# Block-diagonal key and query operands of a delta-rule kernel: masked copies on ScalarE replaced by transfers into buffers zeroed once

### Which function is being tuned?

```python
def delta_rule(q, k, v, beta):          # q, k, v: SiLU of a short causal convolution; q, k L2-normalised per head
    q = q * dk ** (-0.5)
    def step(S, inp):
        q_t, k_t, v_t, b_t = inp
        v_new = (v_t - einsum('bhd,bhdm->bhm', k_t, S)) * b_t[..., None]
        S = S + einsum('bhd,bhm->bhdm', k_t, v_new)
        return (S, einsum('bhd,bhdm->bhm', q_t, S))
    S, o = lax.scan(step, S0, (q, k, v, beta))
    return o
# attention(x): y = cond(x, cond_8); q, k, v from y @ W.T; beta = sigmoid(y @ Wb.T)
#   o = delta_rule(...); o = o * rsqrt(mean(o * o) + eps) * o_norm_w; return o @ Wo.T
x = x + attention(cond(x, cond_8))
x = x + spikes(square(relu(map(x, cond_8) @ W_fc.T)) @ W_proj.T)    # 5 steps, mean of the spikes
```

### What does the change do?

Both operands get two buffers, used by windows in turn, with the head in front of the channel block. They are zeroed once at the start, keys by VectorE and queries by GpSimd. From then on the sync engine fills only the parts that are not zero: eight transfers of 16 partitions x 256 elements (16 KB) per window and operand, within SBUF, in the order of a SYNC_PLAN that also holds the stores. The queries of a window now are contiguous, so their SiLU writes window by window; keys times beta and values keep four windows. Beta gets its minus sign when it is spread, so the later negative constants become positive. The residual is added into x, with a small buffer between. The `heads` pieces leave the plans of ScalarE and VectorE; nothing else in the plans moves.

```diff
-        k_heads = sb("k_heads", [P, CB, HB, B * WIN])
-        q_heads = sb("q_heads", [P, CB, HB, B * WIN])
+        k_heads = sb("k_heads", [P, 2, HB, CB * B * WIN])
+        q_heads = sb("q_heads", [P, 2, HB, CB * B * WIN])
...
+        SYNC_PLAN = """
+            keys 0, queries 0, keys 1, queries 1, keys 2, queries 2, keys 3, queries 3, keys 4, queries 4, keys 5,
+            store 0, queries 5, keys 6, store 1, queries 6, keys 7, queries 7, store 2, store 3, store 4, store 5,
+            store 6, store 7"""
...
+            def place(heads, flat, w, slot, landed):
+                for h in range(HB):
+                    rows = slice(h * D, (h + 1) * D)
+                    sp.dma_start(heads[rows, w % 2, h, :], flat[rows, slot, :, :, :].rearrange("p a b t -> p (a b t)")
+                                 ).then_inc(landed[w % 2], 16)
+
+            def place_keys(w):
+                sp.wait_ge(key_ready, chunk_of(w) + 1)
+                if w >= 2:
+                    sp.wait_ge(gram_full, w - 1)
+                else:
+                    sp.wait_ge(blank_ready, 2)
+                place(k_heads, kbT, w, w % SLOTS, k_placed)
+
+            def place_queries(w):
+                sp.wait_ge(act_ready[2], chunk_of(w) + 1)
+                if w >= 2:
+                    sp.wait_ge(score_full, w - 1)
+                place(q_heads, qT, w, w, q_placed)
...
+            pool.memset(q_heads[:, :, :, :], 0.0).then_inc(blank_ready, 1)
...
             def scale_keys(c):
                 t0, n = CHUNKS[c]
-                kb = kbT[:, :, :, t0:t0 + n].rearrange("p a b t -> p (a b) t")
                 evicted(pool, ("rs", c))
+                if (t0 + n) // WIN > SLOTS:
+                    pool.wait_ge(resid_full, (t0 + n) // WIN - SLOTS)
...
-            def first_heads(w):
-
-                dve.wait_ge(key_ready, 1)
-                for h in range(HB // 2, HB):
-                    last = dve.tensor_scalar(k_heads[:, :, h, :].rearrange("p a (b t) -> p a b t", b=B), window(kbT, w),
-                                             const["neg_head"][:, h:h + 1], None, ALU.mult)
-                last.then_inc(first_kh_ready, 1)
+            def blank(_):
+
+                dve.memset(k_heads[:, :, :, :], 0.0).then_inc(blank_ready, 1)
...
+                if i == 2:
+                    for j in range(n // WIN):
+                        here = slice(j * WIN, (j + 1) * WIN)
+                        last = act.activation(qT[:, t0 // WIN + j, :, :, :],
+                                              acc[:, i, :, 0:B * n].rearrange("p a (b t) -> p a b t", b=B)[:, :, :, here],
+                                              ACT.Silu)
...
                 freed(("bs", c), act.activation(beta_wide[:, :, 0:n], src[:, 0:CB * B * n].rearrange("p (x t) -> p x t", t=n),
-                                                ACT.Identity, scale=0.5, bias=half_col))
+                                                ACT.Identity, scale=-0.5, bias=const["minus_half"]))
...
-            def head_keys(w):
-
-                act.wait_ge(key_ready, chunk_of(w) + 1)
-                if w:
-                    act.wait_ge(gram_full, w)
-                else:
-                    act.wait_ge(const_loaded, 16)
-                for h in range(HB if w else HB // 2):
-                    last = act.activation(k_heads[:, :, h, :].rearrange("p a (b t) -> p a b t", b=B), window(kbT, w), ACT.Copy,
-                                          scale=const["neg_head"][:, h:h + 1])
-                last.then_inc(kh_ready, 1)
-
-            def head_queries(w):
+            def query_squares(w):
+
                 act.wait_ge(act_ready[2], chunk_of(w) + 1)
-                if w:
-                    act.wait_ge(score_full, w)
                 if w >= 2:
                     act.wait_ge(answer_full, w - 1)
-                for h in range(HB):
-                    last = act.activation(q_heads[:, :, h, :].rearrange("p a (b t) -> p a b t", b=B), window(qT, w), ACT.Copy,
-                                          scale=const["head"][:, h:h + 1])
-                last.then_inc(qh_ready, 1)
-                act.activation(q_sq[:, w % 2, :, :, :], window(qT, w), ACT.Square).then_inc(qsq_ready, 1)
+                act.activation(q_sq[:, w % 2, :, :, :], qT[:, w, :, :, :], ACT.Square).then_inc(qsq_ready, 1)
...
             def gram(w):
 
-                pe.wait_ge(kh_ready, w + 1)
-                if w == 0:
-                    pe.wait_ge(first_kh_ready, 1)
+                pe.wait_ge(*placed(k_placed, w))
                 if w:
                     pe.wait_ge(lower_raw, w)
                 for a in range(CB):
                     for b in range(B):
                         last = pe.matmul(banks[rows_of(b), GRAM, a * 256:(a + 1) * 256], kT[:, w, a, b, :],
-                                         k_heads[:, a, :, rows_of(b)], start=True, stop=True, skip_group_check=True)
+                                         k_heads[:, w % 2, :, a * P + b * WIN:a * P + (b + 1) * WIN], start=True, stop=True, skip_group_check=True)
```

More of the change, by code:

```diff
@@ L27 @@
 CROSSED = (0, 1, 3, 5)
-CONST_COLUMNS = {"ident": P, "head": 8, "neg_head": 8, "neg_state": 16, "neg_causal": 32, "pick": 16,
-                 "strict": 16, "half": 1, "early": 1, "member": 2}
+CONST_COLUMNS = {"ident": P, "head": 8, "own_state": 16, "causal": 32, "pick": 16,
+                 "strict": 16, "minus_half": 1, "early": 1, "member": 2}
 def spike_thresholds():
@@ L87, in build @@
     HALF = WIN // 2
+    SLOTS = 4
     def chunk_of(w):
@@ L104, in build @@
             at += n
-        ident, half_col = const["ident"], const["half"]
+        ident = const["ident"]
         col = sb("col", [P, 3 * CB * TAPS + 2 * CB + 1 + B])
@@ L139, in build @@
         k_norm = sb("k_norm", [P, CB * B, WMAX])
-        qT = sb("qT", [P, CB, B, T])
+        qT = sb("qT", [P, NW, CB, B, WIN])
         kT = sb("kT", [P, NW, CB, B, WIN])
-        kbT = sb("kbT", [P, CB, B, T])
+        kbT = sb("kbT", [P, SLOTS, CB, B, WIN])
         TILES = B * WMAX // P
@@ L149, in build @@
         key_tmp = sb("key_tmp", [P, TILES * H])
-        vT = sb("vT", [P, NW, CB, B, WIN])
-        k_heads = sb("k_heads", [P, CB, HB, B * WIN])
-        q_heads = sb("q_heads", [P, CB, HB, B * WIN])
+        vT = sb("vT", [P, SLOTS, CB, B, WIN])
+        k_heads = sb("k_heads", [P, 2, HB, CB * B * WIN])
+        q_heads = sb("q_heads", [P, 2, HB, CB * B * WIN])
         q_sq = sb("q_sq", [P, 2, CB, B, WIN])
@@ L170, in build @@
         oT = sb("oT", [P, CB, P])
-        x2T = sb("x2T", [P, CB, B, T])
+        mixed = sb("mixed", [P, 2, CB, B, WIN])
         banks = ctx.enter_context(nc.psum_tensor("banks", [P, 8, 512], F32))
@@ L185, in build @@
             "head_ready", "conv_done", "ksq_ready", "key_ready", "value_ready"))
-        (kh_ready, first_kh_ready, qh_ready, qsq_ready, gram_full, gram_ready, lower_raw) = map(sem, (
-            "kh_ready", "first_kh_ready", "qh_ready", "qsq_ready", "gram_full", "gram_ready", "lower_raw"))
+        k_placed, q_placed = [sem("k_placed0"), sem("k_placed1")], [sem("q_placed0"), sem("q_placed1")]
+        (blank_ready, qsq_ready, gram_full, gram_ready, lower_raw) = map(sem, (
+            "blank_ready", "qsq_ready", "gram_full", "gram_ready", "lower_raw"))
         (resid_full, half_ready, cross_full, resid_read) = map(sem, ("resid_full", "half_ready", "cross_full", "resid_read"))
@@ L203, in build @@
         PLAN = """
-            lora 0, y 0, k 0, lora 1, v 0, silu_k 0, q 0, beta 0, ss 0, bs 0, silu_v 0, y 1, rs 0, silu_q 0, heads 0,
-            k 1, gram 0, queries 0, silu_k 1, value 0, v 1, ss 1, q 1, beta 1, answer_state 0, lora 2, map 0, bs 1,
-            rs 1, score 0, k_tok 0, silu_v 1, silu_q 1, heads 1, cross 0, y 2, gram 1, k 2, queries 1, add_state 0,
+            lora 0, y 0, k 0, lora 1, v 0, silu_k 0, q 0, beta 0, ss 0, bs 0, silu_v 0, y 1, rs 0, silu_q 0,             k 1, gram 0, queries 0, silu_k 1, value 0, v 1, ss 1, q 1, beta 1, answer_state 0, lora 2, map 0, bs 1,
@@ L207, in build @@
+            rs 1, score 0, k_tok 0, silu_v 1, silu_q 1, cross 0, y 2, gram 1, k 2, queries 1, add_state 0,
             v 2, value 1, state 1, q 2, k_tok 1, silu_k 2, answer_own 0, score 1, ss 2, beta 2, cross 1, gram 2,
-            heads 2, lora 3, value 2, map 1, bs 2, queries 2, add_state 1, map 2, k_tok 2, silu_v 2, silu_q 2,
-            state 2, rs 2, answer_state 1, oT 0, answer_own 1, map 3, heads 3, y 3, x2 0, score 2, k 3, queries 3,
+            lora 3, value 2, map 1, bs 2, queries 2, add_state 1, map 2, k_tok 2, silu_v 2, silu_q 2,
@@ L210, in build @@
+            state 2, rs 2, answer_state 1, oT 0, answer_own 1, map 3, y 3, x2 0, score 2, k 3, queries 3,
             gram 3, v 3, q 3, add_state 2, silu_k 3, oT 1, value 3, answer_state 2, z_tok 0, k_tok 3, score 3,
-            beta 3, state 3, answer_own 2, z 0, x2 1, ss 3, heads 4, z_tok 1, cross 3, gram 4, oT 2, lora 4,
```

(77 more changed lines are left out.)

6 lines of the change are left out of this document (3 added, 3 removed).

### What does the profiler show before the change?

One profiled execution on the slowest core, in us unless ns is written; L12 is line 12 of the kernel. 1 busy time (PEld: TensorE's weight loads), 2 busy tenths in 40 slices (PEclk: granted clock), 3 DMA queues, 4 the chain that ended last, 5 costly groups with the idle time before them and its releaser, 6 DMA issues.

```text
span 287.0 us, 8338 instructions; the slowest of 8 cores (281.5 to 287.0 us)
## 1 busy us (share of the span) xinstructions
PE 232.7 (81%) x3384; PEld 190.5 (66%) x3384; DVE 209.8 (73%) x511; ACT 148.1 (52%) x361; POOL 124.6 (43%) x267
## 2 busy tenths in 40 slices
PE   0596759739869799598599999899997959997882
PEld 0485548526648496377488997687795838886772
DVE  0025449995996999928697999896899989934423
ACT  0345693564955757817284388499331526415240
POOL 0000007444178789361779811586589504015100
PEclk9996886977968999879779999999999986999999
DMA  6996000000000000000000000000000000000000
GB/s 111 358 307 232 2 2 0 2 0 2 3 2 3 0 6 0 0 2 2 5 1 2 3 2 19 5 2 22 2 2 0 21 0 22 3 2 21 18 21 18
DMA packets 3926, 8.81 MB, mean 31 GB/s; under 512 B 688, under 2 KB 2352, under 8 KB 3504
## 3 DMA queue, kind: packets, MB, share of 16 engines
q1 hardware_dynamic: 3888, 8.28, 9.4%
HBM read 7.23 MB, written 1.05 MB: 29 GB/s over the span
## 4 chain that ended last, share of the span: by engine, by line
PE 38%; DVE 30%; ACT 11%; POOL 10%; issue 7%; DMA 2%; SPq 1%; DVEq 0%; ACTq 0%; POOLq 0%
DVE prod L577 9%; DVE acc L469 7%; PE banks L1165 6%; PE banks L1176 6%; DVE u_lane L583 5%; PE banks L1087 5%; ACT k_heads L789 3%; PE banks L946 2%; ACT q_heads L800 2%; PE banks L920 2%; DMA BsT<-w_bs 2%; PE banks L1146 2%; PE banks L929 2%; ACT acc L732 2%; PE banks L1100 1%
## 5 line engine op out<-in xcount | busy, mean ns | idle before, releaser
L469 DVE SCALAR_TENSOR_TENSOR acc<-pre,col,acc 128x256 f32<-128x256 f32 (+1 forms) x90 | 48.0, 600 | 13.6 <-ACT acc L732 13.6
L577 DVE TENSOR_TENSOR prod<-lower,u_lane 128x64 f32<-128x64 f32 (+7 forms) x128 | 52.3, 448 | 0.7
L583 DVE TENSOR_REDUCE u_lane<-prod 128x16 f32<-128x64 f32 (+7 forms) x128 | 42.7, 373 | 0.0
L1165 PE MATMUL banks<-region,WfcT 128*128 128x128 f32 x256 | 32.3, 288 | 1.6 <-ACT region L864 1.6
L1165 PEld LDWEIGHTS banks<-region,WfcT 128*128 128x128 f32 x256 | 31.4, 204 | 2.2 <-issue 2.2
L1176 PE MATMUL banks<-region,WprojT 128*128 128x128 f32 x256 | 31.8, 285 | 0.0
L1176 PEld LDWEIGHTS banks<-region,WprojT 128*128 128x128 f32 x256 | 30.9, 201 | 1.2 <-issue 1.2
L946 PE MATMUL banks<-yT,WqkvT 128*128 128x256 f32 (+1 forms) x120 | 28.7, 395 | 2.3 <-ACT yT L703 1.3
L946 PEld LDWEIGHTS banks<-yT,WqkvT 128*128 128x128 f32 x120 | 22.7, 228 | 7.4 <-issue 2.4
L800 ACT ACTIVATE q_heads<-qT,cst 128x256 f32<-128x256 f32 x64 | 26.4, 504 | 0.0
L1087 PE MATMUL banks<-state,qT 128*32 128x128 f32 x112 | 25.4, 393 | 0.0
(11 more groups left out here) (117 smaller groups left out, 446.1 us busy)
## 6 DMA issues: line engine op xcount, KB each, us to landing
region<-w_map SPq DMA_DIRECT2D x1, 2048.0 KB, 11.3
WfcT<-w_fc SPq DMA_DIRECT2D x1, 1024.0 KB, 14.8
WprojT<-w_proj SPq DMA_DIRECT2D x1, 1024.0 KB, 17.5
out<-region SPq DMA_DIRECT2D x8, 128.0 KB, 1.7
WqkvT<-w_qkv SPq DMA_DIRECT2D x3, 256.0 KB, 6.7
xT<-x SPq DMA_DIRECT2D x3, 256.0 KB, 6.3
xT<-x SPq DMA_DIRECT2D x2, 128.0 KB, 5.5
WbaseT<-w_base SPq DMA_DIRECT2D x1, 256.0 KB, 4.6
```

The source lines that it names most:

```text
L469: done[a] = tick(dve.scalar_tensor_tensor(out=part, in0=pre[:, c % 2, s, a * B:(a + 1) * B, k:k + n], scalar=taps[:, s, a, k:k + 1], in1=p ...
L577: made[h] = tick(dve.tensor_tensor(prod[:, h, :, :, 0:n], row.broadcast_to([P, MH // 2, BLK, n]), u[:, half[h], start:end].rearrange("p m ...
L583: done[h] = tick(dve.tensor_reduce(u[:, half[h], end - BLK:end], prod[:, h, :, :, 0:n], AX_X, ALU.add))
L1165: last = pe.matmul(dst[:, f * P:(f + 1) * P], WfcT[:, k, at:at + P], zT[:, k * P:(k + 1) * P], start=(k == 0), stop=(k == CB - 1))
```

### How fast was the old version?

| | before |
|---|---|
| time, median of 3 runs | 288.76 us (288.17 to 291.04) |
| profiled execution, span of the slowest core | 287.0 us (cores: 281.5 to 287.0) |
| TensorE, matmuls busy | 232.7 us, 81% |
| VectorE busy | 209.8 us, 73% |
| ScalarE busy | 148.1 us, 52% |
| GpSimd busy | 124.6 us, 43% |
| chain that ended last | PE 38%, DVE 30%, ACT 11%, POOL 10%, issue 7% |
| mean granted TensorE clock, dies 0 and 1 | 0.927, 0.918 |

### What was expected?

The prediction saw the change acting where ScalarE's masked copies, in program order, feed TensorE, with VectorE and TensorE limiting the gain. It summed 288.8 - 9.5 + 1 and forecast 280 us, range 271 to 288.

### Faster or slower?

The edit cost 1.4% of the run time.

The changed kernel takes 292.39 us (median of 4 runs, 291.60 to 292.83) against 289.31 us (4 runs) for the kernel before: ratio 1.0143, 95% interval 1.011 to 1.0177. It is 1.4% slower, where 280 us was forecast (range 271 to 288).

The account below looks back on a forecast made before the run.

Parts of the forecast that it names:

- the first key product starts 3 us later, mostly hidden: Window 0: transfers take about 5 us against 1.7 for copies, plus 3, mostly hidden by ScalarE freed of 3.3 us of queries.
- eight transfers cost 4.5 to 5 us, issue and landing: Each window's operand: about 0.33 to 0.4 us per issue, 1.7 to land, judged by the stores; 4.5 to 5 us.
- stores sharing the queue and extra instructions add about 1: Sync engine's in-order queue shared by stores and operands, plus three extra ScalarE instructions for queries: about 1 us added.
- 14 us off the chain, two thirds let through: Masking before Gram and score products: 14 us off the chain, VectorE and TensorE letting perhaps two thirds through, minus 9 to 10.
- The rival named in the prediction: 128 small transfers on one queue deliver later than ScalarE; TensorE waits some 2 us in several windows, 293; slower by over 1%: 0.13.

### Why was the prediction wrong?

**Main cause of the outcome.** Window 0's key operand arrives too late. Eight transfers follow each other on one queue 0.61 to 0.63 us apart, and the last lands 1.8 us after its issue began: 6.2 us from finished keys to the first key-key product, where eight masked copies shared by two engines took 1.8. With copies for that one operand and transfers for all others, the first product starts 4.4 us earlier and the kernel's span falls by 6.1 us (259.2 to 253.1, from the start of the key scaling), more than the 4.2 us by which the change had lengthened it. With all transfers replaced by copies and the rest of the change kept, the ratio to the kernel before was 1.0013 (0.9987 to 1.0039).

**Step "the first key product starts 3 us later, mostly hidden": this is the step that failed.** The argument was that ScalarE, freed of 3.3 us of query copies right behind that product, makes the delay good. The path, from the start of the key scaling, median of eight cores:

| us | before | after | copies for window 0's keys alone |
|---|---|---|---|
| first key product starts | 2.7 | 7.1 | 2.7 |
| TensorE has done the eight projection products behind it | 5.85 | 12.70 | 5.85 |
| ScalarE takes them up | 9.08 | 12.73 | 7.61 |
| VectorE starts to convolve them | 10.4 | 14.1 | 9.0 |
| solve of window 0 starts | 18.3 | 22.5 | 16.8 |
| that solve takes | 4.3 | 6.5 | 5.2 |
| key product of window 1 starts | 31.9 | 36.4 | 29.4 |

The relief was real and in the right place. In the kernel before, TensorE's eight products lay ready for 3.2 us while ScalarE was busy, for most of it with its query copies, and a delay of 3 us with nothing behind it would have vanished in that. But the delay was 6.85 us: 4.45 by which the product started late, not 3, and 2.4 because TensorE ran slowly behind its wait. ScalarE's 3.2 us hid that much of it; 3.7 us passed on to the convolution and 4.2 to the solve. With half the transfers on a second queue, the eight products were done 3.8 us later than before and the convolution started only 0.7 later, which is the same 3.2 hidden. The lines, first of the kernel before, then of the changed one (start, us, engine, line):

```profile
35.97 1.89 PE L946 MATMUL banks<-yT,WqkvT 128*128 128x256 f32 x8
36.41 3.29 ACT L800 ACTIVATE q_heads<-qT,cst 128x256 f32<-128x256 f32 x8
41.10 0.58 ACT L729 ACTIVATE pre<-banks 128x512 f32<-128x512 f32 x1
```

```profile
44.25 0.60 ACT L765 ACTIVATE pre<-banks 128x512 f32<-128x512 f32 x1 [1.66 <-PE banks L975]
```

Two things made the delay larger than its first 4.4 us.

- TensorE stood still for 5.3 us and then ran 7 us at a granted clock of 0.58 where it had had 1.00: the next 16 and 8 products took 1.94 + 3.45 us instead of 1.07 + 1.89. The Trainium skill, TensorE: Matmul & The Clock Gate, section "HAM oscillation", describes how gaps in matmul work bring the lower rate back; by that rule, the trace agrees, with the 0.58 behind this gap. The kernel before lost clock in the same way one window later, behind 4.7 us of waiting for window 1's copies (1.94 and 3.12 us for the same products), so part of this loss was moved and not added.
- VectorE's solve now met GpSimd's scaling of chunk 1 in full. Two multiplications of VectorE over 128x128 elements took 1.42 us together while GpSimd was at work, and 0.48 in the kernel before, where the clash fell on a convolution instead (4.91 us there, 2.42 in the changed kernel). The solve took 6.5 us instead of 4.3, and its result was 6.4 us late. The Trainium skill, SBUF — State Buffer, section "SBUF: two separate sides", states that the port pair shared by VectorE and GpSimd is an exclusive lock and not a split of bandwidth. By that rule, the trace agrees with its 1.42 and 4.91 us. The clash comes with an early start too: with copies for window 0 the solve took 5.0 to 6.1 us. TensorE waits for this result, 5.8 us in the changed kernel, 2.4 or 4.9 by core with copies for window 0, mostly 0.8 before.

These are lines of VectorE's timeline in the changed kernel, then GpSimd's over the same stretch (start, us, engine, line):

```profile
55.56 1.42 DVE L617 TENSOR_TENSOR prod<-lower,u_lane 128x128 f32<-128x128 f32 x2
57.30 1.35 DVE L617 TENSOR_TENSOR prod<-lower,u_lane 128x192 f32<-128x192 f32 x2
60.53 0.45 DVE L633 STREAM_TRANSPOSE u_tok<-u_lane 128x256 f32<-128x256 f32 x1
60.90 2.42 DVE L507 SCALAR_TENSOR_TENSOR acc<-pre,col,acc 128x256 f32<-128x256 f32 x6
```

```profile
55.38 0.72 POOL L423 TENSOR_TENSOR kbT<-kT,beta_wide 128x256 f32<-128x256 f32 x1
56.06 0.78 POOL L421 TENSOR_TENSOR kT<-k_act,k_norm 128x256 f32<-128x256 f32 x1
57.60 1.63 POOL L428 TENSOR_TENSOR vT<-v_act,beta_wide 128x256 f32<-128x256 f32 x2
```

and VectorE's in the kernel before:

```profile
51.35 0.48 DVE L577 TENSOR_TENSOR prod<-lower,u_lane 128x128 f32<-128x128 f32 x2
52.14 0.62 DVE L577 TENSOR_TENSOR prod<-lower,u_lane 128x192 f32<-128x192 f32 x2
54.64 0.45 DVE L593 STREAM_TRANSPOSE u_tok<-u_lane 128x256 f32<-128x256 f32 x1
55.01 4.91 DVE L469 SCALAR_TENSOR_TENSOR acc<-pre,col,acc 128x256 f32<-128x256 f32 x6
```

**Step "eight transfers cost 4.5 to 5 us, issue and landing": too small.** It took the issue time of the stores, 0.332 us. The transfers within SBUF took 0.574 in the median, and eight of them 6.1 us for window 0 (6.1 to 8.3 over all windows of that core) from the first issue to the last landing. With four of the eight issued from a second queue the first product started 2.2 us earlier.

**Step "stores sharing the queue and extra instructions add about 1": too small.** The first store waits for VectorE's spikes at 178.3 us, and window 5's queries stood behind it: 2.2 us of TensorE waiting, the product with these queries 3.8 us later than before (counted from the key scaling; with the queries ahead of that store still 1.9), and the granted clock 0.76 over the 10 us around it where it had been 1.00. Window 6's product came 3.8 us earlier with the two exchanged, of which 1.2 us reached the end when only this was mended and 1.7 us when window 0 was mended too.

**Step "14 us off the chain, two thirds let through": right at first, too large at the end.** It counted 2 us off window 1 and, with the query copies, 8.3 off window 2. With window 0's keys copied, these started 2.5 and 5.6 us earlier than before the change: all of the first and two thirds of the second, as said. With both waits mended 4.7 us were left at window 7 and 3.6 at the end (251.4 against 255.0). Leaving out all operand work gave no more than 1.0 us beyond that at any window up to the last. So of the 14 us 3.6 to 4.7 came through, a quarter to a third. With both mended VectorE was busy for 51.5 of the 60 us between 90 and 150 and TensorE for 51.6, which fits that these two limit the middle, but no run shows that by itself. Even without either wait the forecast of 280 would have been too low: that kernel took 284.4 us.

**The rival named in the prediction** was that transfers in order on one queue, behind other waits and stores, deliver too late, ending at 293. The time was near it, 292.4, and such a result had been given 0.13, but the mechanism was only half of it. The later wait (2.2 us, behind a store) is the one it described. The main one, at window 0, stood behind nothing else in the queue: it was the length of the eight issues themselves.

### What carries over to other kernels?

A masked copy replaced by many small transfers gains where the data wait anyway, and loses where the consumer stands ready: add the issues one by one, plus one landing, at the first use of every operand, and keep copies for that one. Relief of another engine hides a delay only up to the time for which the late work would have lain ready in front of that engine, here 3.2 of 6.9 us; so look up that slack, and count in the delay what the waiting engine loses after its wait. In an in-order queue nothing that is ready may stand behind something that waits for a later stage.

### What did the hardware show that I had not expected?

The issue of a 16 KB transfer within SBUF held the sync engine for 0.574 us in the median (0.507 to 1.760), longer than the 0.332 us of a 128 KB store to HBM from the same engine. Four issues on each of two queues at once took about 0.6 us each as well (0.60 to 0.85 on ScalarE's queue), and the first product came 2.2 us earlier. For eight in a row on one queue the seven issues ahead of the last took 4.3 us and the last one 1.8 from its start to its landing. The Trainium skill, DMA: Bandwidth & Descriptors, section "Anatomy of one DMA", puts most of the fixed cost of one transfer from GpSimd's path into its completion; for a single transfer from the sync engine the trace agrees (1.2 of 1.8 us come after the issue), while in a row of eight the issues add up and are the larger part.
